# Later start steps for the expert searches of token tiles 2 to 5 in a fused graph and product-key network

**Profile.** One profiled execution on the slowest core, in us unless ns is written; L12 is line 12 of the kernel. 1 busy time (PEld: TensorE's weight loads), 2 busy tenths in 40 slices (PEclk: granted clock), 3 DMA queues, 4 the chain that ended last, 5 costly groups with the idle time before them and its releaser, 6 DMA issues.

```text
span 1374.5 us, 15214 instructions
## 1 busy us (share of the span) xinstructions
PE 1184.8 (86%) x3900; PEld 590.3 (43%) x3901; DVE 917.0 (67%) x2783; ACT 511.1 (37%) x1254; POOL 639.2 (47%) x698
## 2 busy tenths in 40 slices
PE   6999999748989886989999888979988979879597
PEld 3555555534434343443444344434434434334243
DVE  7999712384887775977778767769677766465511
ACT  7887005623343342433333423334433332220010
POOL 1000000055656666766666666666666666613312
PEclk9999999868998999999989999999999999989799
DMA  8997000068989999999999999999999999937443
GB/s 341 419 419 309 0 0 1 0 242 315 339 318 363 358 359 370 352 375 342 368 352 361 351 366 348 366 356 360 356 358 369 362 355 354 378 120 273 175 153 116
DMA packets 107763, 406.07 MB, mean 295 GB/s; under 512 B 11946, under 2 KB 12112, under 8 KB 103332
## 3 DMA queue, kind: packets, MB, share of 16 engines
q0 software_dynamic: 92992, 337.10, 65.8%
q1 hardware_dynamic: 14692, 68.07, 12.7%
HBM read 353.24 MB, written 53.00 MB: 296 GB/s over the span
## 4 chain that ended last, share of the span: by engine, by line
PE 45%; DVE 31%; issue 12%; another core or an unknown queue 5%; DVEq 3%; ACT 2%; DMA 2%; ACTq 0%; POOL 0%; SPq 0%; POOLq 0%
PE tr L1786 15%; DVE big L1313 12%; PE acc L1580 7%; PE acc L1608 6%; DVE AT L1313 5%; PE acc L1714 4%; DVE topi L1183 3%; PE tr L1883 3%; PE acc L1657 2%; PE acc L1687 2%; DVE top L1178 2%; PE tr L1861 2%; PE acc L1698 1%; DVE pos L1203 1%
## 5 line engine op out<-in xcount | busy, mean ns | idle before, releaser
L587 POOL DMA_INDIRECT big<-in_wdu,idx x460 | 436.9, 950 | 518.9 <-DVE idx L1377 279.1
L1786 PE MATMUL tr<-big,diag 128*128 128x512 f32 x920 | 448.0, 624 | 54.1 <-issue 35.8
L883 ACT ACTIVATE diag<-ident,inner 128x128 f32<-128x128 f32 x576 | 196.0, 394 | 412.9 <-DVE inner L1313 119.4
L1313 DVE CUSTOM_DVE_ANT_0 big<-big,acc,prob 128x512 f32<-128x512 f32 x460 | 319.7, 739 | 7.0 <-issue 6.8
L1786 PEld LDWEIGHTS tr<-big,diag 128*128 128x128 f32 x920 | 175.9, 198 | 281.2 <-issue 249.5
L587 POOL DMA_INDIRECT AT<-in_wdu,idx x168 | 159.6, 950 | 89.6 <-issue 45.1
L1786 PE MATMUL tr<-AT,diag 128*128 128x512 f32 x336 | 166.8, 632 | 14.6 <-issue 14.0
L1313 DVE CUSTOM_DVE_ANT_0 AT<-AT,acc,prob 128x512 f32<-128x512 f32 x168 | 117.1, 740 | 3.6 <-issue 3.5
L1580 PE MATMUL acc<-outT,diag 128*128 128x512 f16 (+1 forms) x600 | 112.6, 349 | 4.0 <-ACT diag L689 3.8
L1786 PEld LDWEIGHTS tr<-AT,diag 128*128 128x128 f32 x336 | 65.3, 201 | 96.0 <-issue 90.0
L996 DVE TENSOR_SCALAR outT<-big 128x1280 f16<-128x1280 f16 x200 | 96.6, 547 | 6.0 <-PE acc L1580 3.1
(11 more groups left out here) (301 smaller groups left out, 1102.3 us busy)
## 6 DMA issues: line engine op xcount, KB each, us to landing
sorted_rows<-big SPq DMA_DIRECT2D x33, 1280.0 KB, 32.9
big<-in_we SPq DMA_DIRECT2D x8, 1024.0 KB, 14.3
big<-in_wdu,idx POOLq DMA_INDIRECT x460
x<-sorted_rows SPq DMA_DIRECT2D x14, 512.5 KB, 3.5
AT<-in_wdu,idx POOLq DMA_INDIRECT x168
x<-in_x SPq DMA_DIRECT2D x1, 2304.0 KB
qk<-in_wq SPq DMA_DIRECT2D x1, 2048.0 KB, 15.5
big<-in_w0t SPq DMA_DIRECT2D x1, 1024.0 KB, 12.3
```

Source lines behind the costliest of these rows:

```text
L587: pool.indirect_dma_start(out=k.slot[r * GS + s], out_offset=None, in_=k.wdu_d, in_offset=bass.IndirectOffsetOnAxis(ap=k.idx[i % 2][:, j:j ...
L883: ins = act.activation(k.diag[:, c * P:(c + 1) * P], to, ACT.Relu, scale=k.inner[:, j:j + 1])
L1313: ins = dve.tensor_tensor_reduce(out=row, in0=row, in1=k.Y[i % 2] if i < NT - 1 else k.Yh[j // WIDTH], scale=k.prob[:, (i % 2) * HK + j:(i ...
L1786: ins = pe.matmul(k.O[i % 2], k.diag[:, c:c + P], row, start=(g == 0 and s == 0), stop=(g == groups_of(i) - 1 and s == GS - 1))
```

**Timings so far.**

| | before |
|---|---|
| median of three executions | 1379.81 us |
| the profiled execution, its own time | 1376.45 us |
| its span in the profile | 1374.5 us |
| TensorE busy | 1184.8 us (86%) |
| VectorE busy | 917.0 us (67%) |
| GpSimd busy | 639.2 us (47%) |
| ScalarE busy | 511.1 us (37%) |
| indirect DMAs of the gathers (q0), share of 16 engines | 65.8% |
| mean rate over the span | 295 GB/s |

**Task.**

```
x = x + gcn(layernorm(x))            # graph convolution, batch norm, GELU
# second layer, y = layernorm(x):
q = (y @ Wq + bq).reshape(-1, 8, 128);  q1, q2 = q[..., :64], q[..., 64:]
s1t, i1 = top_k(q1 . keys[:, 0], 8);    s2t, i2 = top_k(q2 . keys[:, 1], 8)
scores, best = top_k(s1t[:, None] + s2t[None, :], 8)      # of the 64 sums, per head
indices = i1 * 256 + i2 at best
inner = einsum('bd,bhkd->bhk', y, w_down[indices])
out = einsum('bhk,bhkd->bd', relu(inner) * softmax(scores), w_up[indices])
x = x + out
x = x + graph_conv(layernorm(x));  x = x + expert_of_8(layernorm(x))
```

**Modification.** Only tables of step numbers change. `SECOND`, the search for tile 2, had its layer norm from step -28 on, its queries at -18, -13, -9 and -4, its eight scores from -14 to 7 in threes, and its sums at step 14; now the layer norm is from -20 on, the queries are at -10, -6, -2 and 2, the scores from -6 to 8 in twos, and the sums at 15. The searches for tiles 3, 4 and 5 had the places of `STEADY` (queries at -28, -20, -12, -4, scores from -24 to 4 in fours, sums at 13); now each has a table of its own. Row numbers are issued six steps after `sums`.

```diff
-SECOND = Places(-28, -23, -21, -18, 2, [-18, -13, -9, -4], 4, [3 * h - 14 for h in range(H)], 3, 2, 14)
+
+
+def nearing(queries, scores, m_lag, sums):
+
+    q = queries[0]
+    return Places(q - 10, q - 5, q - 3, q, 2, queries, 4, scores, 3, m_lag, sums)
+
+
+SECOND = nearing([-10, -6, -2, 2], [-6, -4, -2, 0, 2, 4, 6, 8], 2, 15)
+THIRD = nearing([-14, -9, -5, 0], [-10, -8, -5, -3, -1, 1, 4, 6], 2, 14)
+FOURTH = nearing([-19, -13, -8, -2], [-15, -12, -9, -7, -4, -1, 2, 4], 2, 14)
+FIFTH = nearing([-23, -17, -11, -4], [-19, -16, -13, -10, -7, -4, 0, 3], 3, 13)
+SEARCHES = [None, FIRST, SECOND, THIRD, FOURTH, FIFTH, STEADY]
 
 
 def at_search(i, g):
 
-    return [(i + a, FINAL if i + a == NT - 1 else (None, FIRST, SECOND, STEADY)[min(i + a, 3)], g - NG * (a - 1)) for a in (1, 2, 3) if i + a < NT and (a < 3 or i + a > 2)]
+    return [(i + a, FINAL if i + a == NT - 1 else SEARCHES[min(i + a, 6)], g - NG * (a - 1)) for a in (1, 2, 3) if i + a < NT and (a < 3 or i + a > 2)]
```

**Outcome.** The edit hardly moved the run time (+0.38%).

| | before | after |
|---|---|---|
| median of 33 runs each | 1379.6 us | 1383.6 us |
| ratio after to before, with its 95% interval | | 1.0038 [1.0024, 1.0052] |
| the profiled execution, its own time | 1376.45 us | 1379.56 us |
| its span | 1374.5 us | 1377.6 us |
| TensorE busy | 1184.8 us | 1181.5 us |

The kernel became slower by about 5 us (1379.6 x 0.0038). Both profiles have 15214 instructions and the same busy times within 0.3%: no work was added, so the question is where the engines and the transfers wait.

A forecast was written before the change was run, and what follows sets the result against it. Transfers of gathered rows were taken to set the pace, held back in the first tile. 1.5 + 1.8, about 3.3 us, plus less than another microsecond from sooner slots, gave 1379.8 - 3.8 = 1376 us, 8 times in 10 between 1369 and 1382.

The forecast's parts named there:

- the row numbers of the second tile (tile 1) come 3.3 us sooner: End of first tile: work moved out ahead of step 25 takes about 3.3 us off GpSimd's 6.4 us wait.
- the query off TensorE: First tile, ahead of the second tile's last scores at step 16: one query fewer on that path, 1.8 us gained.
- The heads off VectorE: First tile, ahead of step 25: one head's maxima and most of its find leave VectorE, about 1.5 us gained.
- the work which comes back in later tiles: Second to fifth tiles: at most about ten heads return in each, VectorE has 4 of 20 us idle; nothing charged.
- the transfers set the pace from the second tile on: Once the second tile is under way, gathered-row transfers bound the kernel: DMA engines busy 0.98, moving 364 GB/s.
- The strongest way to slower: Third tile: GpSimd waits for row numbers as at the second, some 6 us less 3 gained, 1383 us; no separate chance.

**Why the prediction was wrong.**

The forecast was 1376 us, 3.8 faster, and 1369 to 1382 eight times in ten, with slower by over 0.5% at one in ten; measured was 1383.6 us, slower by 0.38% [0.24, 0.52]. The main cause of the measured outcome is the new table of the third token tile's search (tile 2), which stands later and more densely around the boundary between tile 0 and tile 1; whether it is the lateness or the density was not separated. With the new places of this search, and only the fourth tile's table eased beside them, the kernel took 1.0078 [1.0051, 1.0106] times the time of before; with the new tables of the fourth to sixth tiles alone 1.0010 [0.9986, 1.0033]; with the third tile's search half way 1.0022 [0.9995, 1.0049].

- **That VectorE's and TensorE's work taken out ahead of step 25 lets the row numbers of the second tile (tile 1) come 3.3 us sooner: the step that failed.** The work was taken out, as forecast: VectorE's load from 380 to 400 us fell from 19.0 to 15.4 us. The row numbers came 1.9 us sooner in the profiled pair, but that lead was there at the second tile's first maxima (321.8 against 323.7 us), ahead of anything moved. From these maxima to the second tile's first gather both kernels took 64.1 us: the gain was nothing. GpSimd's wait for the row numbers went only from 6.4 to 6.2 us. Term by term: the query off TensorE, forecast at 1.8 us, brought 0.0, for from the first maxima to the second tile's sums both kernels took 44.7 us. The heads off VectorE, forecast at 1.5 us, did spare 1.9 behind the sums, and a stop of VectorE that was 2.0 us longer (3.58 against 1.62) took it back. Over eight traces with a later third-tile search, the way from the first maxima to the second tile's first gather took 62.4 to 72.2 us, 66.9 in the mean, against 64.6 in the three with the old one; in two of them GpSimd's wait for the row numbers was 10.1 and 10.2 us where kernels with the old places had 4.9 on the same chip. The forecast took durations of instructions as the path's price. The path was made of waits above all: VectorE stood 11.8 us in one piece ahead of the second tile's maxima before, and 11.2 after, for scores that come by way of TensorE and ScalarE.

- **That the work which comes back in later tiles costs nothing, because VectorE has 4 of 20 us idle there: a term set to 0 that was about 2.3 us over the second tile.** In the eight steps before the third tile's first gather, GpSimd took 23.1 to 23.3 us in all three traces with the old places and 25.2 to 27.0 in all eight with later ones (means 23.2 and 26.0); the steps of the second tile before these took 0.6 us less. The forecast asked about VectorE's mean load. The time went into GpSimd's waits for free places in the ring of 11 steps, which grew from 13.6 to 16.9 us in the means (second tile's second gather to third tile's first). What makes them longer was not the same in every kernel. In the kernel after, VectorE stops in the middle of the third tile's last finds for 8.9 us in pieces, with nothing that it waits for in the profile; TensorE then has no new diagonals and idles 10.5 us; gathers wait 3.46, 2.09 and 1.32 us; and the transfers move 308 GB/s from 460 to 480 us instead of 377. But with the new places of the third tile's search alone there was no such stop of VectorE, TensorE idled 3.7 us at most there, and the loss was 0.78% [0.51, 1.06] all the same. So that stop is one form of the loss and not its cause. Neither did the loss go away when 48 instructions were put ahead of VectorE's stream or 96 ahead of TensorE's, and the kernel before with 48 ahead stayed at 1.0003 [0.9982, 1.0023], so it is not a matter of where instructions lie in memory. With the third tile's index finds left out (about 7 us of VectorE's work in the second tile) the eight steps still took 25.2 us.

- **What the dense places cost TensorE was left out.** From step 25 to the next tile's first step TensorE took 25.2 to 26.6 us with the later search, and 19.2 to 20.6 with the old one, 5.3 us more in the profiled pair. A query took 1.95 us by the rows, near the 1.8 of the forecast. One query and two score groups more, and a group of small transposes less, make 2.5 us; eight matmuls at half the clock (0.50 from 400.0 to 403.4 us) cost 1.8; and TensorE's idle time grew by 1.2. What of the 5.3 us reaches the kernel's time was not measured.

- **That the transfers set the pace from the second tile on was right**, and it is why a small loss stays. With the DMA engines 0.94 to 0.99 busy from 400 to 500 us before, microseconds in which they are not fed are hardly made up later. The forecast used that in one direction only, for gains.

- **The strongest way to slower, that GpSimd waits for the third tile's row numbers, 1383 us, came near by its number and not by its cause**, which is luck. GpSimd did not wait for those row numbers: they were ready at 473.1 us, and the third tile's first gather went out at 479.9. What GpSimd waited for was a free place in the ring.

What stays open: by which wait the dense places delay the ring, since the form differs between kernels with the same third-tile places; what VectorE's stops are, since they appear in before as well, with no waiting shown, and at different lengths; why the way to the second tile scatters by as much as 10 us between kernels with the same tables; and a part of the loss beyond the third tile: from the third tile's first gather to the fifth's the eight traces with the new later tables take 185.9 to 189.4 us and the three without 185.0 to 186.7, which the timing of those tables alone (1.0010) does not bear out.

**What to carry to other kernels.**

Moving work out of a crowded stretch helps only if the chain that sets its end runs through that work. Here it ran through a wait of VectorE for scores that come from TensorE by way of ScalarE, and the busy time around such a wait is not a price: 3.5 us of VectorE's load left a 20 us window, and the wait at its end lost 0.2. Before a lead is counted as a gain, look whether it is there ahead of the first moved instruction, as the 1.9 us were here. And where transfers pace a pipeline through a ring, moved work is not free because a window has idle shares: here the waits for free places grew by 3.3 us where VectorE had had 4 of 20 us idle.

**What was not expected of the hardware.**

- In the kernel after, matmuls whose end the profile puts at 392.2 us released their reader only at 398.0 us, 5.8 us later; in the kernel before, queries that end at 397.9 us by the profile released theirs at 407.8, 9.9 us later. Starts of matmuls in these rows can be trusted more than ends, and an idle TensorE in them may not be idle. That the end is an estimate is stated by the Trainium skill, "Perfetto Trace Analysis", section "Summary: the profiler window per engine type"; the sizes are these traces'.
- A wait of this kind can look like a stop of VectorE: in the kernel after it stood 13.0 us in one piece from 1115 us, ahead of its copy of the last tile's row numbers. The matmul that it needed ended at 1116.2 us by the profile, and TensorE's release of it stands at 1128.19 us in the trace, 0.02 us before the copy.
- A release that the profile calls "issue" can be a wait for another engine: the 11.2 us ahead of the second tile's maxima ended 0.03 us after the copy that they read, and in the kernel with the third tile's search alone, 4.27 us ahead of a gather ended 1.7 us after TensorE's finished steps, the last thing that it waited for.
- VectorE can stop for 5.4 to 8.9 us, in pieces of 0.3 to 2.1 us between instructions that mostly take 0.1 to 0.8 us, with no wait that the profile shows. With 96 instructions ahead of TensorE's stream or 48 ahead of VectorE's the stop stayed in the same two steps of the program, in the latter kernel mostly in one piece of 8.4 us.
- The time of the kernel before was 1367.9, 1376.7, 1378.9 and 1379.6 us in four sets of runs, a spread of 0.9%, over twice what the change did; only ratios within one set say anything here.
